# Moving the LayerNorm-2 casts and squares of two token tiles, and half of their LayerNorm-2 outputs, from ScalarE to GpSimd

**Profile.** One profiled execution on the slowest core, in us unless ns is written; L12 is line 12 of the kernel. 1 busy time (PEld: TensorE's weight loads), 2 busy tenths in 40 slices (PEclk: granted clock), 3 DMA queues, 4 the chain that ended last, 5 costly groups with the idle time before them and its releaser, 6 DMA issues.

```text
span 2004.0 us, 20360 instructions; the slowest of 8 cores (1993.4 to 2004.0 us)
## 1 busy us (share of the span) xinstructions
PE 1626.6 (81%) x6957; PEld 678.2 (34%) x7096; DVE 549.4 (27%) x840; ACT 543.2 (27%) x846; POOL 86.0 (4%) x84
## 2 busy tenths in 40 slices
PE   1488888996757667999999994567999999999764
PEld 0133333442212212444444441122444444444121
DVE  1643333302113522312213031222213223312223
ACT  1233333322223365021120312544210110011422
POOL 0000000000000000000000000111100000000113
PEclk9998888998887767999999996668999999999666
DMA  9321110020064230222211007101003003000112
GB/s 188 78 67 44 47 44 1 1 43 0 1 122 131 36 48 1 42 43 43 43 43 43 1 6 163 42 1 42 1 1 127 1 0 126 1 0 1 42 43 84
DMA packets 47636, 89.58 MB, mean 45 GB/s; under 512 B 1328, under 2 KB 5552, under 8 KB 47536
## 3 DMA queue, kind: packets, MB, share of 16 engines
q1 hardware_dynamic: 30896, 61.01, 9.8%
q0 software_dynamic: 16640, 27.26, 9.3%
HBM read 107.14 MB, written 8.39 MB: 58 GB/s over the span
## 4 chain that ended last, share of the span: by engine, by line
PE 51%; ACT 8%; DVE 6%; DMA 3%; issue 2%; POOL 0%; ACTq 0%; DVEq 0%; POOLq 0%; SPq 0%
PE pb L850 11%; PE pb L824 10%; PE pb L1034 8%; PE pb L1044 8%; PE pb L1087 8%; ACT sbb L625 3%; ACT sbb L627 3%; PE pb L946 2%; PE pb L753 2%; DMA estR<-xkv 2%; DVE R L996 1%; DMA slotD<-wdd 1%; DVE R L907 1%; DVE tmp L711 1%; DVE tmp L706 1%
## 5 line engine op out<-in xcount | busy, mean ns | idle before, releaser
L1034 PE MATMUL pb<-h2x,W 128*128 128x512 bf16 x749 | 184.0, 386 | 3.2 <-ACT slbt L1053 2.0
L1087 PE MATMUL pb<-Dr,wslotE 128*128 128x512 bf16 x752 | 175.7, 394 | 10.6 <-DVE R L1094 9.2
L1044 PE MATMUL pb<-h2x,W 128*128 128x512 bf16 x756 | 181.5, 381 | 0.6
L831 ACT ACTIVATE Gq<-pb,pv 128x512 bf16<-128x512 f32 x128 | 87.9, 687 | 296.0 <-PE pb L824 295.3
L1053 ACT ACTIVATE slbt<-pb 128x512 bf16<-128x512 f32 x96 | 57.3, 597 | 369.2 <-PE pb L1034 365.8
L1058 DVE SCALAR_TENSOR_TENSOR Dr<-slbt,pb 128x512 bf16<-128x512 bf16 x96 | 66.1, 688 | 284.4 <-PE pb L1044 259.8
L865 DVE TENSOR_TENSOR R<-R,pb 128x512 f32<-128x512 f32 x96 | 66.0, 688 | 265.4 <-PE pb L850 265.4
L417 PE MATMUL pb<-W,h 128*128 128x512 bf16 x485 | 124.7, 394 | 3.3 <-issue 1.8
L824 PE MATMUL pb<-h2x,W 128*128 128x512 bf16 x500 | 119.2, 399 | 9.3 <-ACT Gq L831 6.8
L433 PE MATMUL pb<-slotD,h 128*128 128x512 bf16 x507 | 121.5, 381 | 0.3
L1087 PEld LDWEIGHTS pb<-Dr,wslotE 128*128 128x128 bf16 x768 | 77.0, 101 | 107.6 <-issue 23.4
(11 more groups left out here) (92 smaller groups left out, 1478.1 us busy)
## 6 DMA issues: line engine op xcount, KB each, us to landing
xq<-xkv SPq DMA_DIRECT2D x8, 2048.0 KB, 10.2
estR<-xkv SPq DMA_DIRECT2D x32, 256.0 KB, 3.4
W<-wff POOLq DMA_DIRECT2D x4, 2048.0 KB, 20.5
slotD<-wff POOLq DMA_DIRECT2D x4, 2048.0 KB, 18.3
estR<-xkv SPq DMA_DIRECT2D x4, 2048.0 KB, 12.8
y<-xq SPq DMA_DIRECT2D x4, 2048.0 KB, 7.1
W<-wgT SPq DMA_DIRECT2D x3, 2048.0 KB, 10.2
W<-wuT SPq DMA_DIRECT2D x3, 2048.0 KB, 17.0
```

The source lines that it names most:

```text
L831: se = b.op("scalar", lambda e, jj=jj, t=t, qq=qq, bk=bk: e.activation(Gq[:, jj * NOWN + t * NT: jj * NOWN + (t + 1) * NT], bk["ap"][:, :] ...
L1034: b.op("tensor", lambda e, hc=hc, kc=kc, t=t, bA=bA: e.matmul(bA["ap"][:, :], W0[:, kc * 1024 + hc * 128: kc * 1024 + (hc + 1) * 128], h2x ...
L1044: b.op("tensor", lambda e, hc=hc, kc=kc, t=t, bB=bB: e.matmul(bB["ap"][:, :], W1[:, kc * 1024 + hc * 128: kc * 1024 + (hc + 1) * 128], h2x ...
L1087: b.op("tensor", lambda e, m=m, hc=hc, t=t, wds=wds, bk=bk: e.matmul(bk["ap"][:, :], wds[:, hc * 1024 + m * 128: hc * 1024 + (m + 1) * 128 ...
```

**Starting point.**

- time, median of 3 (lowest to highest): 2005.43 us (2004.14 to 2005.8)
- the profiled execution: its time, and the span of its slowest core: 2005.5 us, 2004.0 us
- PE / PEld / DVE / ACT / POOL busy share: 81% / 34% / 27% / 27% / 4%
- chain that ended last, by engine: PE 51%, ACT 8%, DVE 6%, DMA 3%
- last attention matmul group ends; both feed-forward weight loads issued on POOL by: 685.3 us; about 687 us
- ACT, last LN2 output of tile 1, of tile 2, of tile 3 ends: 699.9, 744.2, 787.1 us
- granted TensorE clock from 690 to 705, 705 to 720, 735 to 750, 795 to 810 us: 0.67, 0.53, 0.65, 1.00

**Computes.**

```python
def attn_ref(x, ...):                      # x: (4, 4096, 1024) float32
    h = layer_norm(x, ln1_g, ln1_b)
    q, k, v = h @ wq, h @ wk, h @ wv       # 4 heads of 256
    x = x + linear_attn(q, k, v) @ wo + bo
    h = layer_norm(x, ln2_g, ln2_b)        # "LN2": the change acts here
    x = x + gelu(h @ w_ff1 + b_ff1) @ w_ff2 + b_ff2
    return x @ w_d + b_d

x = layernorm(x + attn_ref(x, ...))                                  # LN3
x = layernorm(x + (silu(x @ wg.T) * (x @ wu.T)) @ wd.T)              # LN4
```

**Change tried.** For tiles 2 and 3 the copies and squares of LN2's `stats` are done by GpSimd (POOL, semaphore `gp2`) with `tensor_copy` and `tensor_mul`. In the apply step of these two tiles the odd chunks get their scale and bias from a GpSimd `tensor_scalar`, while even chunks stay on ScalarE. GpSimd becomes one of the engines of `OWN`, so each of its instructions, those of LN3 and LN4 and its DMA issues too, first waits for its previous instruction that counts on `gp2`. The rest of the diff carries the right semaphore for the temporaries and for `h2x`.

```diff
--- before.py
+++ after.py
@@ -59,7 +59,7 @@
                                 f(eng)
                         getattr(blk, e)(runner)
 
-    OWN = {"vector": "ve", "scalar": "se"}
+    OWN = {"vector": "ve", "scalar": "se", "gpsimd": "gp2"}
 
     def op(self, eng, fn, waits=(), inc=None, inck=1):
         own = self.OWN.get(eng)
@@ -225,7 +225,8 @@
             ap3(dram, row0 * cols + col0, [[cols, 128], [128 * cols, kc_cnt], [1, width]])),
             waits=waits)
 
-    ln_state = {"sbb_free0": 0, "sbb_free1": 0, "tmp_free0": 0, "tmp_free1": 0,
+    ln_state = {"sbb_free0": 0, "sbb_free1": 0,
+                "tmp_free0": ("se", 0), "tmp_free1": ("se", 0),
                 "rowb_free0": 0, "rowb_free1": 0, "rowb_free2": 0, "rowb_free3": 0,
                 "musq_free": 0}
     consts_edges = []
@@ -266,7 +267,7 @@
             b.op("vector", lambda e, mu_ap=mu_ap: e.tensor_mul(
                 tmp0[0:1, :], mu_ap, mu_ap),
                 waits=[("se", se1), ("se", ln_state["musq_free"]),
-                       ("se", ln_state["tmp_free0"])])
+                       ln_state["tmp_free0"]])
             ve3 = b.op("vector", lambda e, bank=bank: e.scalar_tensor_tensor(
                 bank[32:33, :], bank[32:33, :], 1.0 / 1024, tmp0[0:1, :],
                 ALU.mult, ALU.subtract), inc="ve")
@@ -300,7 +301,7 @@
                 tmp = tmp0 if c % 2 == 0 else tmp1
                 b.op("vector", lambda e, c=c, tmp=tmp, bank=bm["ap"], f=xsrc_c:
                      e.tensor_sub(tmp[:, :], f(c), bank[:, :]),
-                     waits=[("te", bc_done), ("se", ln_state[f"tmp_free{c % 2}"])],
+                     waits=[("te", bc_done), ln_state[f"tmp_free{c % 2}"]],
                      inc="ve")
                 apply_out(c, tmp, br["ap"])
             Pool.rel(bm, "ve", b.cnt["ve"])
@@ -611,28 +612,36 @@
 
     b.begin("PB")
 
-    def mk_ln(t, xsrc_c, kind, extra_stat_waits=()):
+    def mk_ln(t, xsrc_c, kind, extra_stat_waits=(), cast_eng="scalar"):
         odd = (t % 2 == 1) and (kind in ("ln2", "ln4") or (kind == "ln3" and t == 1))
         lnS = bst[4] if odd else bst[6]
         lnB_ = bst[5] if odd else bst[7]
         ch = {"lnS": lnS, "lnB": lnB_}
+
+        cast_sem = "gp2" if cast_eng == "gpsimd" else "se"
 
         def stats():
             for c in range(CH):
                 xb = sbb[:, (c % 2) * 512:(c % 2) * 512 + 512]
                 xq_ = sbb[:, 1024 + (c % 2) * 512:1024 + (c % 2) * 512 + 512]
                 vw = list(extra_stat_waits) + [("te", ln_state[f"sbb_free{c % 2}"])]
-                ve1 = b.op("scalar", lambda e, c=c, xb=xb: e.activation(
-                    xb, xsrc_c(c), AF.Identity), waits=vw, inc="se")
-                ve2 = b.op("scalar", lambda e, xb=xb, xq_=xq_: e.activation(
-                    xq_, xb, AF.Square), inc="se")
+                if cast_eng == "gpsimd":
+                    ve1 = b.op("gpsimd", lambda e, c=c, xb=xb: e.tensor_copy(
+                        xb, xsrc_c(c)), waits=vw, inc="gp2")
+                    ve2 = b.op("gpsimd", lambda e, xb=xb, xq_=xq_: e.tensor_mul(
+                        xq_, xb, xb), inc="gp2")
+                else:
+                    ve1 = b.op("scalar", lambda e, c=c, xb=xb: e.activation(
+                        xb, xsrc_c(c), AF.Identity), waits=vw, inc="se")
+                    ve2 = b.op("scalar", lambda e, xb=xb, xq_=xq_: e.activation(
+                        xq_, xb, AF.Square), inc="se")
                 b.op("tensor", lambda e, xb=xb, c=c: e.matmul(
                     lnS["ap"][0:1, :], onescol, xb, start=(c == 0), stop=False,
                     skip_group_check=True),
-                    waits=[("se", ve1)] + (Pool.w(lnS) if c == 0 else []))
+                    waits=[(cast_sem, ve1)] + (Pool.w(lnS) if c == 0 else []))
                 te = b.op("tensor", lambda e, xq_=xq_, c=c: e.matmul(
                     lnS["ap"][32:33, :], onescol, xq_, start=(c == 0), stop=False,
-                    skip_group_check=True), waits=[("se", ve2)], inc="te")
+                    skip_group_check=True), waits=[(cast_sem, ve2)], inc="te")
                 ln_state[f"sbb_free{c % 2}"] = te
             ch["stat_done"] = b.cnt["te"]
 
@@ -695,7 +704,7 @@
 
     x1_ve = [0] * 4
     L2 = []
-    h2_ready = [0] * 4
+    h2_ready = [[] for _ in range(4)]
     attn_tile_te = [0] * 4
 
     def l2_apply(t, clo=0, chi=CH):
@@ -707,18 +716,25 @@
                 tmp[:, :], R1[:, c * NOWN + t * NT: c * NOWN + (t + 1) * NT],
                 lnB_["ap"][:, :]),
                 waits=[("te", ch["bc_done"]),
-                       ("se", ln_state[f"tmp_free{c % 2}"])], inc="ve")
+                       ln_state[f"tmp_free{c % 2}"]], inc="ve")
             ve = b.op("vector", lambda e, tmp=tmp: e.tensor_mul(
                 tmp[:, :], tmp[:, :], lnS["ap"][:, :]), inc="ve")
-            se = b.op("scalar", lambda e, c=c, t=t, tmp=tmp: e.activation(
-                h2x[:, c * NOWN + t * NT: c * NOWN + (t + 1) * NT], tmp[:, :],
-                AF.Identity, scale=ln2g(c), bias=ln2b(c)),
-                waits=[("ve", ve), ("te", attn_tile_te[t])], inc="se")
-            ln_state[f"tmp_free{c % 2}"] = se
+            if t >= 2 and c % 2 == 1:
+                gp = b.op("gpsimd", lambda e, c=c, t=t, tmp=tmp: e.tensor_scalar(
+                    h2x[:, c * NOWN + t * NT: c * NOWN + (t + 1) * NT],
+                    tmp[:, :], ln2g(c), ln2b(c), ALU.mult, ALU.add),
+                    waits=[("ve", ve), ("te", attn_tile_te[t])], inc="gp2")
+                ln_state[f"tmp_free{c % 2}"] = ("gp2", gp)
+            else:
+                se = b.op("scalar", lambda e, c=c, t=t, tmp=tmp: e.activation(
+                    h2x[:, c * NOWN + t * NT: c * NOWN + (t + 1) * NT], tmp[:, :],
+                    AF.Identity, scale=ln2g(c), bias=ln2b(c)),
+                    waits=[("ve", ve), ("te", attn_tile_te[t])], inc="se")
+                ln_state[f"tmp_free{c % 2}"] = ("se", se)
         if chi == CH:
             Pool.rel(lnB_, "ve", b.cnt["ve"])
             Pool.rel(lnS, "ve", b.cnt["ve"])
-            h2_ready[t] = b.cnt["se"]
+            h2_ready[t] = [("se", b.cnt["se"]), ("gp2", b.cnt["gp2"])]
 
     def attn_hook(t, m):
         if t == 1 and m == 0:
@@ -770,7 +786,8 @@
         x1_ve[t] = b.cnt["ve"]
         attn_tile_te[t] = b.cnt["te"]
         xsrc = lambda c, t=t: R1[:, c * NOWN + t * NT: c * NOWN + (t + 1) * NT]
-        L2.append(mk_ln(t, xsrc, "ln2", extra_stat_waits=[("ve", x1_ve[t])]))
+        L2.append(mk_ln(t, xsrc, "ln2", extra_stat_waits=[("ve", x1_ve[t])],
+                        cast_eng="gpsimd" if t >= 2 else "scalar"))
     attn_all = b.cnt["te"]
     x0_read_ve = b.cnt["ve"]
 
@@ -816,7 +833,7 @@
                 bk = rotA.acquire()
                 for kc in range(CH):
                     w = (Pool.w(bk) + [g1, ("te", g_read_te[t]),
-                                       ("se", h2_ready[t]),
+                                       *h2_ready[t],
                                        ("ve", x0_read_ve)]
                          + ([sy_chunk[(3, 6)], sy_chunk[(3, 7)]]
                             if qq == 0 and t == 0 and jj == 0 else [])
```

**Predicted.** The prediction took TensorE's in-order wait before the small statistics matmuls as the bound where the change acts. About 8 us gained, less GpSimd's self-waits, made net about 6 us: 1999.3 us, range 1994.5 to 2006.0.

**Effect.** Run time stayed within half a per cent, down by 0.22%.

The changed kernel takes 2002.45 us (median of 18 runs, beside 2005.34 us for the kernel before in as many). The ratio of comparable runs is 0.9978, 95% interval 0.9969 to 0.9987: 4.4 us faster (2.6 to 6.2).

A forecast was written before the change was run, and what follows sets the result against it.

The forecast's parts named there:

- the sign: Whole kernel: faster; by over 0.2% was given 0.60, within 0.2% 0.28, slower 0.12.
- the mechanism: LN2 statistics of tiles 2 and 3: TensorE waits in its own queue; POOL is slower than ScalarE but free earlier.
- two mis-sized terms: Stage gain, forecast at about 8 us, and GpSimd's self-waits, at 0.8 us plus perhaps 1 us in LN3.
- Tile 2's statistics would end 9.8 us earlier: LN2, tile 2: POOL starts at about 688 us, 2.06 us a chunk, ending at 705.1 instead of 714.9.
- Tile 3's copies would queue behind GpSimd's last output of tile 2: LN2, tile 3: casts start after about 734.7 us and end at 751.8 against 758.6, 6.8 us earlier.
- The moved outputs would hardly shorten the apply steps: LN2 apply: DVE paces outputs at 1.58 us a chunk; tile 3's waiting Gelu comes about 1.5 us earlier.
- The self-waits would cost 0.8 us at the very end: Last output tile: eight POOL passes lose 0.1 us each, 0.8 us in all; perhaps 1 us more in LN3.
- Sparser small matmuls: TensorE at the statistics: wider spacing may keep the granted clock low for longer; no size given.
- The sum: Whole kernel: about 8 us gained, less the self-waits' 0.8 and perhaps 1 us; net about 6 us.
- the side that was given 0.60: Whole kernel: faster by over 0.2%, chance 0.60.
- The other side, at 2009 us: Slower, chance 0.12: at 2.7 us a POOL chunk, tile 3 ends some 3 us later; with self-waits about 2009 us.

**Why the prediction was right: the sign and the mechanism held, and two mis-sized terms nearly cancelled.**

The main cause of the 4.4 us: TensorE reaches LN2's statistics matmuls early and, in its own queue, waits until their operands are made. ScalarE could make them for tile 2 only after eight LN2 outputs, an activation table load and two Gelus; GpSimd was free and began at once. That shortened the wait, although GpSimd is the slower engine for this work (1.93 us a chunk, ScalarE 1.44). The stage with both feed-forward layers fell from 511.7 to 501.4 us. Behind it 4.8 us were given back, because the change also makes GpSimd wait for its own previous instruction everywhere (a self-wait). That the gain comes from the copies and squares and not from the moved outputs is shown by two runs: with the outputs back on ScalarE the stage fell further, to 493.1 us, and with the outputs moved alone it fell only to 510.2.

- **Tile 2's statistics would end 9.8 us earlier, since GpSimd is free from about 688 us.** Right: GpSimd began at 688.15 and they ended 11.1 us earlier (11.3 on the cores whose traces lack no record). The term was too small by 1.3 us, since the one-input copy takes 0.61 us instead of the 0.72 estimated by VectorE's ratio, and the square, on bfloat16, 1.04 instead of the 1.157 of a float32 pass. With handshakes of about 0.14 instead of 0.09 a chunk came to 1.93 us, not 2.06, which makes 1.0 of the 1.3 us in eight chunks.
- **Tile 3's copies would queue behind GpSimd's last output of tile 2, leaving 6.8 us.** The queueing is in the trace (last output at 732.64, first copy at 733.55), and 9.5 us were left (9.3 on those cores), since the copies began 1.4 us earlier than forecast and the chunks were quicker. The prediction took this queueing as given, but it was the price of the change's second part. With all outputs back on ScalarE the stage took 493.1 us, and the kernel ran at a ratio of 0.9924: two chunks of tile 3 were then made 18 us ahead of need. The prediction did not ask whether the outputs had to stand in that queue.
- **The moved outputs would hardly shorten the apply steps, about 1.5 us at the last Gelu.** Right: ScalarE's outputs of tile 3 took 11.34 us from the first to the last before, and 9.75 with the odd ones moved, a gain of 1.6. From the end of tile 3's statistics to the end of the wait for the Gelu the gain is 1.1 us beside the kernel before (29.7 to 28.6), whose matmuls behind the statistics ran at a higher clock. Moved alone, with nothing else, the outputs gave 1.5 us in the stage and a ratio of 0.9994 (0.9983 to 1.0006).
- **The self-waits would cost 0.8 us at the very end and perhaps 1 us more in LN3.** This term was mis-sized most. A self-wait costs a GpSimd pass 0.18 us, not 0.1: eight passes went from 8.9 to 10.2 us, so the tail lost 1.3. The eight passes of each of the four LN3 applies, where ScalarE turns each result into the next product's operand, were stretched by the same 1.3 us (8.96 to 10.25). Without the self-waits the changed kernel ran at 0.9938 instead of 0.9978, 8 us faster, of which 1.5 us are the stage's own. Added alone to the kernel before they made it slower by a ratio of 1.0040 (1.0019 to 1.0061). The forecast was 1.8 us.
- **Sparser small matmuls might keep the granted clock low.** The clock was lower, but that their spacing is the reason is not shown, and two runs speak against it. For the nine to ten microseconds behind the two statistics stages the clock was 0.80 and 0.94 before, and 0.73 and 0.77 after. The 40 matmuls behind tile 3's took 10.8 us after and 9.6 before, so 1.2 us were lost inside the 10.3 us that the stage gained. But with the outputs moved alone, the statistics being ScalarE's and as dense as before, those 40 took 10.5 us too; and with GpSimd's sparser statistics but without the self-waits the 40 behind tile 2's took 10.3 us, less than the 10.8 of before.
- **The sum.** 8 us in the stage less 2 behind it was forecast; measured were 10.3 less 4.8 in the traces, and 4.4 us by the timed runs. The stage was better than forecast by 2.3 us and the loss behind it larger by 2.8, and nothing in the forecast tied the two: that the net came so near is luck. Whether the kernel is faster by over 0.2%, the side that was given 0.60, the interval of 0.13% to 0.31% leaves undecided.
- **The other side, at 2009 us,** needed GpSimd to take 2.7 us a chunk and to be held up by the descriptors of the two weight loads. Neither came: the first copy began as the second issue ended and took 0.63 us against 0.61 for the others.

What stays open is how the cost of the self-waits is split between the stretches. Around the product with `w_d` it was 0.9 us when they were added to the kernel before and 3.2 when they were taken out of the changed one, with one trace of each. It is also open what lowered the clock behind the statistics. And no run has both improvements, the outputs back on ScalarE and no self-waits, so how far they add is not known.

**What to carry to other kernels.**

Work that another engine waits for in program order belongs on the engine that is free when it becomes possible, even if that engine is slower. What else is put into that engine's queue must not stand ahead of it: the moved outputs saved ScalarE 6.5 us of work and cost 8.3 us of stage, because they held the next tile's copies back. A rule that is added to a shared helper for the sake of a few new instructions acts on all the old ones: price it on every stage that uses the engine, or put the wait on the one instruction that needs it.

**What the runs showed of the hardware.**

The granted clock behind the two statistics stages, in windows of the kernel before, and then of the kernel after:

```profile
715.00:725.00 10.00, 9.95 (x37) 4.08 (x38) 0.90 (x2) 2.65 (x4) 0.00 (x0) 0.80 0.06 11
759.00:768.00 9.00, 9.00 (x40) 3.87 (x38) 1.37 (x2) 2.85 (x5) 0.00 (x0) 0.94 0.00 0
```

```profile
704.00:714.00 10.00, 10.00 (x35) 4.00 (x35) 0.22 (x1) 2.65 (x4) 0.00 (x0) 0.73 1.08 194
749.50:758.80 9.30, 9.30 (x35) 3.82 (x35) 0.13 (x1) 2.65 (x4) 0.00 (x0) 0.77 0.01 2
```

Columns are the window, its length, the busy time of PE, PEld, DVE, ACT and POOL, the granted clock (third from the end), the DMA share and GB/s. TensorE is busy throughout all four windows. The stretch ahead of them differs, with a statistics matmul every 0.72 us before and two every 1.93 us after, but over more kernels the spacing does not order the times. These are the times of the 40 matmuls behind each tile's statistics, in us, medians of the cores whose traces have all 40:

| kernel | a chunk of statistics every | behind tile 2's | behind tile 3's |
|---|---|---|---|
| before | 1.44 us (ScalarE) | 10.8 | 9.6 |
| before, with self-waits | 1.44 us (ScalarE) | 10.8 | 9.6 |
| outputs alone | 1.44 us (ScalarE) | 10.8 | 10.5 |
| after, no self-waits | 1.74 us (GpSimd) | 10.3 | 10.6 |
| after | 1.93 us (GpSimd) | 11.3 | 10.8 |
| after, outputs back | 1.93 us (GpSimd) | 11.3 | 11.4 |

What sets the clock there stays open.

On GpSimd consecutive independent passes overlap: at a duration of 1.157 us they start 1.11 us apart, and with a wait for the previous one 1.30 us apart. So a self-wait costs 0.18 us. A little of it is the overlap that is lost; the rest is idle time that stands in the group row of LN3's passes, charged to no engine. GpSimd is idle for 171.2 us before them, and 167.2 of these end by VectorE; in the kernel before it is 167.0 and 167.0. That leaves 4.0 us over the 28 passes that follow another.

On 128x512 GpSimd took 0.61 us for a copy from float32 to bfloat16, 0.77 for a scale and bias of float32, 1.04 for the square, a product of two bfloat16 operands, and 1.16 with float32. The Trainium skill ("GPSIMD Engine Reference", § 3.1) gives 769 ns for 512 elements in a tight one-input loop, and 2.6 cycles at 1.2 GHz for each element with two inputs, from which 1.11 us is an estimate. The trace agrees for the scale and bias (0.768) and nearly for the float32 product; the bfloat16 product and the copy are faster than either figure.

VectorE was not slowed by GpSimd working beside it, nor the other way about: VectorE's passes took 0.69 us before and after, and GpSimd's squares 1.04 us with and without it. This is the timeline of VectorE in the kernel after, while GpSimd made tile 2's copies and squares:

```profile
690.01 0.69 DVE L715 TENSOR_TENSOR tmp<-R,pb 128x512 f32<-128x512 f32 x1
690.80 0.69 DVE L720 TENSOR_TENSOR tmp<-tmp,pb 128x512 f32<-128x512 f32 x1
```

The Trainium skill ("SBUF — State Buffer", § SBUF: two separate sides) lets a VectorE instruction contend with GpSimd only in a two-port mode or with two inputs in SBUF. These have one in SBUF and one in PSUM, and the trace agrees.
